# A two-layer graph kernel: subtractions moved from GpSimd to VectorE, ranks kept, 36 buckets of 348 nodes instead of 39 of 324

## The chip, the cores and the metric

The kernel runs on one core of one Trainium2 chip. The metric is device time in microseconds, the median of several runs. The engines are TensorE (PE, matmuls, with PEld for its weight loads), VectorE (DVE), ScalarE (ACT), GpSimd (POOL) and SyncE (SP, which issues DMAs).

## The reference

There are 12500 nodes with 32 features and 400000 edges, sorted by destination. Two layers follow each other, each behind a layer norm with a ReLU.

```python
h = relu(layernorm(x))
# layer 0: a weighted Laplacian, summed by source node
diff = h[dst] - h[src]
x = x + segment_sum(edge_weight[:, None] * diff, src, 12500)
h = relu(layernorm(x))
# layer 1: messages by relation, with attention, summed by destination node
msg = einsum('eb,ebo->eo', w_comp[etype], einsum('ei,bio->ebo', h[src], weight))
x_hat, y_hat = h[src] @ A1_w.T + A1_b, h[dst] @ A2_w.T + A2_b + rel_emb[etype]
a = tanh(relu(sum(x_hat * y_hat, -1) / sqrt(32)))
nei = segment_sum(a[:, None] * msg, dst, 12500)
curr = h[src[last edge of each destination]] @ self_loop_weight
x = x + relu(where(in_degree > 0, nei + curr, 0))
```

## The kernel before

The edges are cut into `S` = 125 lists of `SE` = 3200 consecutive edges, each of `TS` = 25 chunks of 128. As the edges are sorted by destination, the destinations of one list lie in a window of 128 nodes. Sources are anywhere, so layer 0, which sums by source, needs a second order. The nodes are cut into `NB` buckets of `BN` nodes (`SORTED` = 39 gives `BN` = 324; `BN` is a multiple of 12), and each list puts its edges into a slot of the bucket of their source. A bucket has `SLOTS` = 128 slots per list. If one had more, the flag `unfit` sends all engines to a general path with an indirect gather and scatter per chunk. The program has four stages.

**Start** (to 259 us): loads, layer norm, turned index columns.

**Lists** (259 to 1193 us), 125 turns. VectorE marks each edge's bucket (`bucket_hots`, L1599, 25 x 40 columns, `NBP` being `NB` rounded up to even). TensorE counts and ranks; VectorE picks the rank of each edge in its bucket (L1617, reduced by L1620 into `rank`), copies it doubled to `rank_now` (L1623), keeps the largest in `rank_max` (L1624), and marks slots (`hot_space`, L1626). `payload_hots` (L1608, five instructions) spreads what each edge carries over its bucket's column. TensorE moves the payload into slots (`fill_slots`, L1224). Each turn works on its own list and on the marks of the next. After the last one `rank_max` is reduced (L1641) and the flag is made.

**Buckets** (1193 to 2786 us). Loop over `NB` buckets, inside it over 6 batches `q` of 21 lists (the last of 20). For a batch:

1. SyncE spreads the slot rows over all partitions (L610), VectorE turns them to one-hot `at_slot` in place (`slot_windows`, L1717, issued three batches ahead);
2. TensorE picks the destination rows with three matmuls per list (`pick_rows`, L1244), two batches ahead;
3. ScalarE multiplies by the edge weights into `value` (`values`, L994), 21 instructions;
4. `value` is f32, and its upper 16 bits, read as bf16, are its first part. GpSimd subtracts: second = value - high(value), third = second - high(second) (`lower_parts`, L844 and L846, 128 x 21 x 33 elements, or 20 x 33);
5. VectorE compares node numbers with the slots' (`node_hots`, L1726, in `RUNS` = 3 runs of 7 lists, 7 x `BN` elements, two kinds of size since the last batch is short);
6. TensorE adds the three parts into `lap_ps` (`add_values`, L1257, one matmul per list with `BN` columns). Run r of VectorE's next batch waits until run r of this one is added, since the buffer is shared.

Buffers of `value` and `at_slot` are three deep; the first of `value` is a view of `sq_space`. When a bucket is full, ScalarE copies it (L1002), TensorE turns it (`turn_sums`, L1266, behind batch 0 of the next bucket), and it is stored to `lap_rows`. A final load of `lap_rows` brings all sums back.

**Edge turns** (2900 to 6811 us): layer 1, 125 turns. In each GpSimd gathers 25 x 128 source rows (`gather_turn`, L827).

The order on each engine is written out by hand; engines meet by semaphores. The wait that the buckets' subtractions have is this one, and the adding of batch q waits for `s_parts`:

```python
pool.wait_ge(s_value, batches(k, q) + (1 + 2))   # L842
...
pe.wait_ge(s_parts, batches(k, q) + 1)           # L1252
```

Of the kernel before, what the change touches and what calls it, by code (L numbers as in the profile page):

```python
# [5 lines left out]
ALU = mybir.AluOpType  # L6
ACT = mybir.ActivationFunctionType
AX_X = mybir.AxisListType.X
F32 = mybir.dt.float32
I32 = mybir.dt.int32  # L10
U32 = mybir.dt.uint32
BF16 = mybir.dt.bfloat16

P = 128
# [15 lines left out]
SORTED = 39  # L30
# [52 lines left out]
def gnn_kernel(nc, x, src, dst, edge_type_86, edge_weight, L1_gnn_weight, L1_gnn_w_comp,  # L83
# [36 lines left out]
    assert HALF <= 256 and 2 * PER_BANK >= TS and NB * BN <= NT and NB * BN >= NP and len(BATCH) == BATCHES and BS * F <= 1024  # L120
# [8 lines left out]
    lap_rows = nc.dram_tensor("lap_rows", ((NB + 1) * BN, M1), F32).ap()  # L129
# [17 lines left out]
    with ExitStack() as ctx:  # L147
# [151 lines left out]
        def in_lists(name, shape, dt=F32):  # L299
            return list_time.enter_context(nc.sbuf_tensor(name, shape, dt))  # L300
# [12 lines left out]
        rank = in_lists("rank", [P, TS], BF16)  # L313
        rank_max = in_lists("rank_max", [P, TS])
# [206 lines left out]
        def _(sp):  # L521
            with nc.allow_non_contiguous_dma(reason="small weights"):
# [20 lines left out]
                sp.dma_start(u_dram[NP:NT, :], zeros.bitcast(BF16)[:, 0:3 * M1]).then_inc(s_tails, 16)  # L543
                sp.dma_start(h0_parts[NP:NT, :], zeros.bitcast(BF16)[:, 0:3 * F]).then_inc(s_tails, 16)
# [33 lines left out]
                sp.wait_ge(s_tails, 48)  # L578
# [162 lines left out]
        def _(pool):  # L741
# [25 lines left out]
            pool.wait_ge(s_tails, 48)  # L767
# [70 lines left out]
            def lower_parts(k, q):  # L838

                a, e = BATCH[q]  # L840
                n, v, high = e - a, value[q % 3], value_high[q % 3]
                pool.wait_ge(s_value, batches(k, q) + (1 + 2))  # L842
                pool.sem_inc(s_gate, 1)
                nc.gpsimd.tensor_tensor(v[:, 0:n, 1, :], v[:, 0:n, 0, :], high[:, 0:n, 0:M1, 1], ALU.subtract).then_inc(s_second, 1)  # L844
                pool.wait_ge(s_second, batches(k, q) + 1)
                nc.gpsimd.tensor_tensor(v[:, 0:n, 2, :], v[:, 0:n, 1, :], high[:, 0:n, M1:2 * M1, 1], ALU.subtract).then_inc(s_parts, 1)  # L846

            with pool.If(unfit == 0):
                with pool.Fori(0, NB) as k:
                    for q in range(BATCHES):  # L850
                        lower_parts(k, q)
# [608 lines left out]
        def _(dve):  # L1460
# [101 lines left out]
            dve.wait_ge(s_tails, 48)  # L1562
# [10 lines left out]
            nc.vector.memset(rank_max[:], 0.0).then_inc(s_v, 1)  # L1573
# [8 lines left out]
            steps.n += 10  # L1582
# [30 lines left out]
            def list_turn(i, after):  # L1613
# [4 lines left out]
                dve.wait_ge(s_picked, i + (1 + ONE))  # L1618
                with nc.allow_low_precision(reason="one rank and zeros"):
                    nc.vector.tensor_reduce(rank[:], picks, AX_X, ALU.add).then_inc(s_ranked, 1)  # L1620
                dve.wait_ge(s_ranked, i * 2 + 1)
                dve.wait_ge(s_permuted, i + ONE)
                nc.vector.tensor_copy(rank_now[:], rank[:].unsqueeze(2).broadcast_to([P, TS, 2])).then_inc(s_ranked, 1)  # L1623
                nc.vector.tensor_tensor(rank_max[:], rank_max[:], rank[:], ALU.max)  # L1624
# [16 lines left out]
            steps.done(nc.vector.tensor_reduce(over[:], rank_max[:], AX_X, ALU.max))  # L1641
# [76 lines left out]

            def node_hots(k, q, r):
# [11 lines left out]
            def bucket_turn(k, last=False):  # L1731
                for q in range(BATCHES):
                    if not (last and q + 3 >= BATCHES):
                        slot_windows(k, q + 3)
                    for r in range(RUNS):
                        node_hots(k, q, r)
# [60 lines left out]
            with dve.If(unfit == 0):  # L1797
# [198 lines left out]
```

## Time and profile before

| What | us |
|---|---|
| Median of 3 runs | 6813.48 (6813.42 to 6813.73) |
| Profiled execution, its own time | 6812.81 |
| Span in the profile | 6811.0 |
| VectorE busy | 4687.6 (69%) |
| TensorE busy | 4431.5 (65%) |
| GpSimd busy | 3931.8 (58%) |
| ScalarE busy | 1635.6 (24%) |
| Mean granted clock of TensorE | 0.77 of full speed |

The chain that ended last is by GpSimd 40% (the gathers of L827), issue 28% and VectorE 25%. These are averages over stages that have different limits; the rows further down are by stage. "Issue" is time in which an engine waited for nothing that the profile shows.

### The profile page before, as it was taken

Reading aid. Unit: us, or ns where it says so; the run is one execution under the profiler, and the core shown is the slowest. Engines: PE = TensorE matmul, PEld = TensorE weight load, DVE = VectorE, ACT = ScalarE, POOL = GpSimd, SP = SyncE. Lnnn points to the kernel's source line nnn. Section 1 sums busy time; section 2 is a strip of 40 time slices with the busy share of each in tenths; the row PEclk is TensorE's granted clock in tenths of the full one; section 3 lists DMA queues with packets and bytes.
Section 4 is the critical chain, followed back from the end, with each engine's and each line's share of the span. In section 5 each row is a group of like instructions: output and inputs, shape, how many; then the busy total and the mean of one; then the engine's idle time right before and its main releaser. Section 6 shows DMA issues by size and latency. Waiting matters only on the chain.

```text
span 6811.0 us, 161779 instructions
## 1 busy us (share of the span) xinstructions
PE 4431.5 (65%) x62016; PEld 3286.1 (48%) x62016; DVE 4687.6 (69%) x5815; ACT 1635.6 (24%) x7049; POOL 3931.8 (58%) x3626
## 2 busy tenths in 40 slices
PE   1467676777887777566666666666666666666665
PEld 1455555666666666444444444444444444444443
DVE  2999999999999999654545555554545555454554
ACT  2222222666666666200000000000000000000000
POOL 0000000655665555577777777777777777777775
PEclk9788888999999999666666666666666666666666
DMA  4000000222222222200000000000000000000001
GB/s 177 17 5 5 5 5 21 102 101 101 103 99 101 101 101 101 70 14 15 14 14 15 14 15 14 15 14 14 15 14 15 14 15 14 14 15 14 15 14 31
DMA packets 210402, 266.34 MB, mean 39 GB/s; under 512 B 126762, under 2 KB 176891, under 8 KB 207425
## 3 DMA queue, kind: packets, MB, share of 16 engines
q1 hardware_dynamic: 108675, 197.35, 8.4%
q0 software_dynamic: 101680, 68.38, 5.0%
q8 instruction: 27, 0.44, 0.0%
q14 instruction: 20, 0.16, 0.0%
HBM read 230.45 MB, written 35.04 MB: 39 GB/s over the span
## 4 chain that ended last, share of the span: by engine, by line
POOL 40%; issue 28%; DVE 25%; PE 2%; another core or an unknown queue 1%; ACT 1%; DMA 1%; DVEq 0%; POOLq 0%; ACTq 0%; SPq 0%
POOL rows_x L827 40%; DVE node_hot L1726 11%; DVE hot_space L1608 6%; DVE rank L1620 2%; DVE at_slot L1717 1%; DVE sq_space L1617 1%; DVE sq_space L1599 1%; PE bank L1257 1%; DVE rank_max L1624 0%; ACT value L994 0%; PE bank L1348 0%; DVE coef_at L1788 0%; PE bank L1284 0%; PE bank L1244 0%
## 5 line engine op out<-in xcount | busy, mean ns | idle before, releaser
L827 POOL DMA_INDIRECT rows_x<-h,idx x3125 | 2972.5, 951 | 1004.9 <-issue 994.3
L1766 DVE TENSOR_TENSOR pair<-rows_x,bank 128x330 f32<-128x330 f32 x375 | 165.2, 442 | 1756.1 <-PE bank L1298 933.2
L1284 PE MATMUL bank<-key_rows,ident 125*128 125x512 bf16 x1750 | 917.4, 551 | 681.8 <-DVE at_dst L1744 570.6
L1726 DVE TENSOR_TENSOR node_hot<-node_no,node_now 128x2268 bf16<-128x2268 bf16 (+1 forms) x702 | 1333.3, 1951 | 0.0
L844 POOL TENSOR_TENSOR sq_space<-sq_space 128x693 f32<-128x693 f32 x78 | 172.3, 2209 | 1509.9 <-ACT sq_space L994 1509.9
L1284 PEld LDWEIGHTS bank<-key_rows,ident 125*128 (+1 forms) x1750 | 219.6, 130 | 1370.3 <-DVE at_dst L1744 919.3
L1311 PE MATMUL bank<-coef_at,rows_x 128*32 128x119 f32 x6250 | 368.9, 404 | 710.6 <-DVE coef_at L1788 710.6
L1257 PE MATMUL bank<-node_hot,value 128*99 128x324 bf16 x3237 | 557.9, 317 | 206.2 <-DVE node_hot L1726 197.0
L1311 PEld LDWEIGHTS bank<-coef_at,rows_x 128*32 128x32 f32 x6250 | 317.4, 171 | 733.1 <-issue 730.3
L994 ACT ACTIVATE value<-bank,value 128x32 f32<-128x32 f32 x3237 | 592.0, 353 | 155.9 <-PE bank L1244 155.5
L1043 ACT COPY z_sb<-bank 128x476 f32<-128x476 f32 x250 | 134.5, 538 | 2034.0 <-PE bank L1311 2034.0
L1744 DVE TENSOR_SCALAR at_type<-bank,part 86x512 bf16<-86x512 f32 x875 | 559.4, 684 | 83.1 <-PE bank L1284 61.1
L1744 DVE TENSOR_SCALAR at_dst<-bank,part 128x512 bf16<-128x512 f32 x875 | 560.2, 688 | 19.7 <-PE bank L1284 8.2
L1257 PEld LDWEIGHTS bank<-node_hot,value 128*99 128x99 bf16 x3237 | 388.3, 131 | 337.7 <-DVE node_hot L1726 295.2
L1296 PE MATMUL bank<-rel_parts,at_type 86*128 86x49 bf16 x9375 | 537.5, 192 | 1.0 <-DMA u_window<-u_parts 1.0
L1298 PE MATMUL bank<-u_window,at_dst 128*128 128x33 bf16 x9375 | 530.5, 182 | 0.0
L1296 PEld LDWEIGHTS bank<-rel_parts,at_type 86*128 86x128 bf16 x9375 | 481.3, 100 | 44.4 <-issue 43.3
L1298 PEld LDWEIGHTS bank<-u_window,at_dst 128*128 128x128 bf16 x9375 | 494.2, 101 | 0.0
L1323 PE MATMUL bank<-wblock,z_sb 128*49 128x128 f32 x4250 | 491.1, 274 | 0.7 <-ACT z_sb L1043 0.7
L1224 PE MATMUL bank<-hot_space 128*128 128x200 bf16 x3125 | 380.8, 294 | 150.2 <-DVE hot_space L1626 150.2
L1323 PEld LDWEIGHTS bank<-wblock,z_sb 128*49 128x49 f32 x4250 | 459.3, 124 | 5.4 <-issue 1.1
L844 POOL TENSOR_TENSOR value<-value 128x693 f32<-128x693 f32 (+1 forms) x156 | 266.7, 1709 | 295.8 <-ACT value L994 295.8
(203 smaller groups left out, 6511.9 us busy)
## 6 DMA issues: line engine op xcount, KB each, us to landing
at_slot<-slot_rows SPq DMA_DIRECT2D x195, 672.0 KB, 3.8
rows_x<-h,idx POOLq DMA_INDIRECT x3125, 2.3
at_slot<-slot_rows SPq DMA_DIRECT2D x39, 640.0 KB, 3.8
lap_sums<-node_rows POOLq DMA_DIRECT2D x5, 1633.5 KB, 27.9
nei_sums<-node_rows POOLq DMA_DIRECT2D x5, 1584.0 KB, 40.7
h<-hn SPq DMA_DIRECT2D x2, 1568.0 KB, 5.2
u_window<-u_parts SPq DMA_DIRECT2D x125, 24.8 KB, 1.7
windows<-h_parts SPq DMA_DIRECT2D x125, 24.0 KB, 1.7
```

The lines of the kernel that those rows point to most:

```text
L827: nc.gpsimd.indirect_dma_start(rows_x[:, i.b, t, 0:F], None, h1_dram, bass.IndirectOffsetOnAxis(ap=idx[:, i.b, t:t + 1], axis=0)).then_inc ...
L844: nc.gpsimd.tensor_tensor(v[:, 0:n, 1, :], v[:, 0:n, 0, :], high[:, 0:n, 0:M1, 1], ALU.subtract).then_inc(s_second, 1)
L994: ins = nc.scalar.mul(v[:, j, 0, 0:F], pick_ps[q % 2][j // 16][:, j % 16 * F:(j % 16 + 1) * F], v[:, j, 0, F:M1])
L1257: ins = nc.tensor.matmul(lap_ps[0:PARTS, 0:BN], value_high[q % 3][:, j, :, 1], node_hot[:, r, j - r * RUN, :], start=a + j == 0, stop=a + ...
L1284: nc.tensor.matmul(spread_ps[n % 2][0:rows, 0:e - a], ident16[0:S, i.ds()].broadcast_to([S, rows]), key_rows[0:S, q, a:e], start=True, sto ...
L1296: nc.tensor.matmul(uv_ps[p][:, o:o + MS], types_t, rel_parts[:, q, :], start=q == 0, stop=False)
L1298: ins = nc.tensor.matmul(uv_ps[p][:, o:o + M1], keys, u_window[:, i.b, q * M1:(q + 1) * M1], start=False, stop=q == 2)
L1311: ins = nc.tensor.matmul(z_ps[c // 4][j * F:(j + 1) * F, (c % 4) * ZC:(c % 4 + 1) * ZC], rows_x[:, i.b, t, 0:F], coef_at[:, t, :, :].rearr ...
L1323: ins = nc.tensor.matmul(r_ps[0:KD * KD, 0:P], z_sb[:, b, :, :].rearrange("p c d -> p (c d)"), wblock[:, b, :], start=b == 0, stop=b == KB ...
L1608: ins = nc.vector.tensor_tensor(pay_hot[:, i.b, :, j, :].rearrange("p t (b c) -> p t b c", c=2), bucket_hot[:, i.b, :, :].rearrange("p t ( ...
L1726: nc.vector.tensor_tensor(node_hot[:, r, 0:n, :].rearrange("p s (m c) -> p s m c", c=2), node_no[:].rearrange("p (m c) -> p m c", c=2).uns ...
L1744: nc.vector.tensor_scalar(to[:, i.b, a:e], spread_ps[n % 2][0:rows, 0:e - a], part[0:rows, 0:1], None, ALU.is_equal).then_inc(s_compared, 1)
```

## The change

The two subtractions of each batch leave GpSimd's program, and VectorE makes them, interleaved with its node hots: behind the first hot of batch q comes the second part of batch q + 1, behind the second hot its third part. `SORTED` goes from 39 to 36: `BN` = 348, `NB` = `NBP` = 36. The buckets then hold 12528 nodes, fewer than the padded 12544, so 16 rows of `lap_rows` are zeroed by one more DMA at the start. Each list's ranks are kept in `ranks_of`, and their maximum is taken once; L1624 and `rank_max` are gone.

```diff
-SORTED = 39
+SORTED = 36
...
+    TAILS = 64 if NB * BN < NP else 48
...
-        rank = in_lists("rank", [P, TS], BF16)
-        rank_max = in_lists("rank_max", [P, TS])
+        ranks_of = in_lists("ranks_of", [P, S, TS], BF16)
...
+                if NB * BN < NP:
+                    sp.dma_start(lap_rows[BN + NB * BN:BN + NP, :], zeros[0:NP - NB * BN, 0:M1]).then_inc(s_tails, 16)
...
-            def lower_parts(k, q):
-
-                a, e = BATCH[q]
-                n, v, high = e - a, value[q % 3], value_high[q % 3]
-                pool.wait_ge(s_value, batches(k, q) + (1 + 2))
-                pool.sem_inc(s_gate, 1)
-                nc.gpsimd.tensor_tensor(v[:, 0:n, 1, :], v[:, 0:n, 0, :], high[:, 0:n, 0:M1, 1], ALU.subtract).then_inc(s_second, 1)
-                pool.wait_ge(s_second, batches(k, q) + 1)
-                nc.gpsimd.tensor_tensor(v[:, 0:n, 2, :], v[:, 0:n, 1, :], high[:, 0:n, M1:2 * M1, 1], ALU.subtract).then_inc(s_parts, 1)
-
             with pool.If(unfit == 0):
-                with pool.Fori(0, NB) as k:
-                    for q in range(BATCHES):
-                        lower_parts(k, q)
...
+                rank = ranks_of[:, i.ds(), :].rearrange("p s t -> p (s t)")
                 with nc.allow_low_precision(reason="one rank and zeros"):
-                    nc.vector.tensor_reduce(rank[:], picks, AX_X, ALU.add).then_inc(s_ranked, 1)
+                    nc.vector.tensor_reduce(rank, picks, AX_X, ALU.add).then_inc(s_ranked, 1)
                 dve.wait_ge(s_ranked, i * 2 + 1)
                 dve.wait_ge(s_permuted, i + ONE)
-                nc.vector.tensor_copy(rank_now[:], rank[:].unsqueeze(2).broadcast_to([P, TS, 2])).then_inc(s_ranked, 1)
-                nc.vector.tensor_tensor(rank_max[:], rank_max[:], rank[:], ALU.max)
+                nc.vector.tensor_scalar(rank_now[:], rank.unsqueeze(2).broadcast_to([P, TS, 2]), 0.0, None, ALU.max).then_inc(s_ranked, 1)
...
-            steps.done(nc.vector.tensor_reduce(over[:], rank_max[:], AX_X, ALU.max))
+            steps.done(nc.vector.tensor_reduce(over[:], ranks_of[:].rearrange("p s t -> p (s t)"), AX_X, ALU.max))
...
+            def second_part(k, q):
+
+                k, q = of_batch(k, q)
+                n, v, high = BATCH[q][1] - BATCH[q][0], value[q % 3], value_high[q % 3]
+                dve.wait_ge(s_value, batches(k, q) + (1 + 2))
+                nc.vector.tensor_tensor(v[:, 0:n, 1, :], v[:, 0:n, 0, :], high[:, 0:n, 0:M1, 1], ALU.subtract).then_inc(s_second, 1)
+
+            def third_part(k, q):
+
+                k, q = of_batch(k, q)
+                n, v, high = BATCH[q][1] - BATCH[q][0], value[q % 3], value_high[q % 3]
+                dve.wait_ge(s_second, batches(k, q) + 1)
+                nc.vector.tensor_tensor(v[:, 0:n, 2, :], v[:, 0:n, 1, :], high[:, 0:n, M1:2 * M1, 1], ALU.subtract).then_inc(s_parts, 1)
...
-                    for r in range(RUNS):
-                        node_hots(k, q, r)
+                    more = not (last and q + 1 >= BATCHES)
+                    node_hots(k, q, 0)
+                    if more:
+                        second_part(k, q + 1)
+                    node_hots(k, q, 1)
+                    if more:
+                        third_part(k, q + 1)
+                    node_hots(k, q, 2)
...
                 slot_windows(0, 2)
+                second_part(0, 0)
+                third_part(0, 0)
                 with dve.Fori(0, NB - 1) as k:
```

On VectorE in the bucket loop, batch 0, before (the names behind "waits" are the semaphores):

```order
L1717 TENSOR_SCALAR at_slot<-at_slot,part 128x2688 [waits slot_rows_spread0]
L1723 ISA
L1724 ISA [waits slot_nodes_copied]
L1726 TENSOR_TENSOR node_hot<-node_no,node_now 128x2268 [waits node_sums_added]
L1724 REGISTER_ALU
L1726 TENSOR_TENSOR node_hot<-node_no,node_now 128x2268 [waits node_sums_added]
L1724 REGISTER_ALU
L1726 TENSOR_TENSOR node_hot<-node_no,node_now 128x2268 [waits node_sums_added]
```

And the same place now, with the line numbers of the changed kernel:

```order
L1705 TENSOR_SCALAR at_slot<-at_slot,part 128x2688 [waits slot_rows_spread0]
L1725 ISA
L1726 ISA [waits slot_nodes_copied]
L1728 TENSOR_TENSOR node_hot<-node_no,node_now 128x2436 [waits node_sums_added]
L1711 REGISTER_ALU
L1712 TENSOR_TENSOR value<-value 128x21x33 [waits slot_values_ready]
L1726 REGISTER_ALU
L1728 TENSOR_TENSOR node_hot<-node_no,node_now 128x2436 [waits node_sums_added]
L1718 REGISTER_ALU
L1719 TENSOR_TENSOR value<-value 128x21x33 [waits slot_values_second_part]
L1726 REGISTER_ALU
L1728 TENSOR_TENSOR node_hot<-node_no,node_now 128x2436 [waits node_sums_added]
```

Two subtractions stand between the three hots, the first with a wait for ScalarE's values; a hot has 168 elements more.

On VectorE in the first turn of the lists' loop, before:

```order
L1617 TENSOR_TENSOR sq_space<-sq_space 128x1000 [waits bucket_ranks_copied]
L1620 TENSOR_REDUCE rank<-sq_space 128x25 [waits bucket_ranks_picked]
L1621 ISA
L1622 REGISTER_ALU [waits slot_ranks_ready]
L1623 COPY rank_now<-rank 128x50 [waits slots_filled]
L1624 TENSOR_TENSOR rank_max<-rank_max,rank 128x25
L1625 REGISTER_ALU
L1626 TENSOR_TENSOR hot_space<-slot_no,rank_now 128x3200 [waits slot_ranks_ready]
```

And now:

```order
L1605 TENSOR_TENSOR sq_space<-sq_space 128x900 [waits bucket_ranks_copied]
L1609 ISA [waits bucket_ranks_picked]
L1609 TENSOR_REDUCE ranks_of<-sq_space 128x25
L1610 ISA
L1611 REGISTER_ALU [waits slot_ranks_ready]
L1612 TENSOR_SCALAR rank_now<-ranks_of 128x50 [waits slots_filled]
L1613 REGISTER_ALU
L1614 TENSOR_TENSOR hot_space<-slot_no,rank_now 128x3200 [waits slot_ranks_ready]
```

L1624 is gone, and the wait ahead of the reduction now stands on an address instruction of its own.

## Rows read from the trace of the kernel before

**Rows 1.** Stages: length, PE, PEld, DVE, ACT, POOL busy, PEclk, DMA share, GB/s.
```profile
259.00:1193.00 934.00, 637.52 (x9536) 530.53 (x9534) 906.78 (x1340) 256.56 (x871) 0.35 (x1) 0.85 0.03 8
1193.00:2786.00 1593.00, 1236.82 (x19591) 1016.58 (x19588) 1592.56 (x933) 1005.66 (x5396) 941.30 (x468) 0.96 0.27 99
2900.00:6811.00 3911.00, 2446.19 (x32084) 1660.85 (x32084) 2010.86 (x3355) 295.82 (x686) 2922.75 (x3082) 0.67 0.09 15
```

**Rows 2.** Group of GpSimd's gathers: count | busy, mean ns | idle before.
```profile
L827 POOL DMA_INDIRECT rows_x<-h,idx x3125 | 2972.5, 951 | 1004.9 <-issue 994.3 <-PE bank L1311 10.6
```

**Rows 3.** VectorE in order of time (start us, us), one bucket.
```profile
1501.82 0.91 DVE L1717 TENSOR_SCALAR at_slot<-at_slot,part 128x2688 bf16<-128x2688 bf16 x1
1502.65 6.13 DVE L1726 TENSOR_TENSOR node_hot<-node_no,node_now 128x2268 bf16<-128x2268 bf16 x3
...
1510.57 4.93 DVE L1726 TENSOR_TENSOR node_hot<-node_no,node_now 128x2268 bf16<-128x2268 bf16 x3
1515.41 0.91 DVE L1717 TENSOR_SCALAR at_slot<-at_slot,part 128x2688 bf16<-128x2688 bf16 x1
...
1542.74 0.91 DVE L1717 TENSOR_SCALAR at_slot<-at_slot,part 128x2688 bf16<-128x2688 bf16 x1
```

**Rows 4.** Line 1726 from 1502 to 1515: ns min/median/max, forms.
```profile
L1726 DVE TENSOR_TENSOR node_hot<-node_no,node_now x6: 1327/1878/2478, 1502.6 to 1514.2; 128x2268 bf16<-128x2268 bf16 x6
```

**Rows 5.** GpSimd in order of time, same bucket.
```profile
1510.01 1.79 POOL L846 TENSOR_TENSOR value<-value 128x660 f32<-128x660 f32 x1
1515.71 1.81 POOL L844 TENSOR_TENSOR sq_space<-sq_space 128x693 f32<-128x693 f32 x1 [3.92 <-ACT sq_space L994]
```

**Rows 6.** TensorE in order of time, same bucket.
```profile
1529.14 1.18 PE L1257 MATMUL bank<-node_hot,sq_space 128*99 128x324 bf16 x7 [1.23 <-DVE node_hot L1726]
1530.16 0.94 PE L1266 MATMUL bank<-three,lapT 99*108 99x33 f32 x6
1530.93 1.73 PE L1244 MATMUL bank<-windows,at_slot 128*128 128x32 bf16 x63
```

**Rows 7.** ScalarE in order of time, same bucket.
```profile
1532.79 3.84 ACT L994 ACTIVATE sq_space<-bank,sq_space 128x32 f32<-128x32 f32 x21 [2.03 <-PE bank L1244]
```

**Rows 8.** TensorE in a later bucket, one batch without an idle gap.
```profile
1783.98 3.13 PE L1257 MATMUL bank<-node_hot,value 128*99 128x324 bf16 x21
```

**Rows 9.** One bucket of the same stage, by window (columns as rows 1).
```profile
1787.00:1828.00 41.00, 32.31 (x500) 26.16 (x498) 41.00 (x24) 25.86 (x142) 26.86 (x14) 0.92 0.28 101
```

**Rows 10.** VectorE in order of time, one turn of the lists.
```profile
501.27 1.20 DVE L1620 TENSOR_REDUCE rank<-sq_space 128x25 bf16<-128x1000 bf16 x1
502.59 0.20 DVE L1623 COPY rank_now<-rank 128x50 bf16<-128x50 bf16 x1
502.71 0.18 DVE L1624 TENSOR_TENSOR rank_max<-rank_max,rank 128x25 f32<-128x25 f32 x1
502.83 1.83 DVE L1626 TENSOR_TENSOR hot_space<-slot_no,rank_now 128x3200 bf16<-128x3200 bf16 x1
504.57 3.03 DVE L1608 TENSOR_TENSOR hot_space<-sq_space,list_now 128x1000 bf16<-128x1000 bf16 x5
507.52 0.67 DVE L1599 TENSOR_TENSOR sq_space<-list_now,bucket_no 128x1000 bf16<-128x1000 bf16 x1
```

**Rows 11.** TensorE in the lists, at the lower clock; VectorE's next copy.
```profile
512.26 4.32 PE L1224 MATMUL bank<-hot_space 128*128 128x200 bf16 x25 [1.31 <-DVE hot_space L1626]
...
517.60 0.21 DVE L1623 COPY rank_now<-rank 128x50 bf16<-128x50 bf16 x1
```

**Rows 12.** Groups of VectorE in other sizes: busy, mean ns.
```profile
L1800 DVE TENSOR_TENSOR w_slots<-pay_space 128x4875 f32<-128x4875 bf16 x1 | 5.2, 5237 | 1.1 <-issue 1.1
...
L1901 DVE TENSOR_TENSOR u_wide<-u_wide,u_parts_sb 128x3234 f32<-128x3234 f32 x1 | 3.5, 3528 | 0.0
```

**Rows 13.** VectorE and TensorE after the last list.
```profile
1164.27 0.18 DVE L1641 TENSOR_REDUCE over<-rank_max 128x1 f32<-128x25 f32 x1
...
1168.34 0.19 PE L1360 MATMUL bank<-tri,odds 128*1 128x1 f32 x2
```

More of the change, by code:

```diff
@@ L119, in gnn_kernel @@
     PARTS = 3 * M1
-    assert HALF <= 256 and 2 * PER_BANK >= TS and NB * BN <= NT and NB * BN >= NP and len(BATCH) == BATCHES and BS * F <= 1024
+    TAILS = 64 if NB * BN < NP else 48
+    assert HALF <= 256 and 2 * PER_BANK >= TS and NB * BN <= NT and NB * BN >= N and len(BATCH) == BATCHES and BS * F <= 1024
     assert all(RUN * (RUNS - 1) < e - a for a, e in BATCH) and C3 <= P and BN <= 512 and PAYS * NBP <= 512
@@ L128, in gnn_kernel @@
     lap_sums = [nc.dram_tensor(f"lap_sums{c}", (NT, F + 1), F32).ap() for c in range(GT)]
-    lap_rows = nc.dram_tensor("lap_rows", ((NB + 1) * BN, M1), F32).ap()
+    lap_rows = nc.dram_tensor("lap_rows", (BN + max(NB * BN, NP), M1), F32).ap()
     h0_parts = nc.dram_tensor("h0_parts", (NT, 3 * F), BF16).ap()
@@ L577, in _ @@
                 sp.wait_ge(s_splitd, 16)
-                sp.wait_ge(s_tails, 48)
+                sp.wait_ge(s_tails, TAILS)
                 def list_moves(i):
@@ L766, in _ @@
             pool.wait_ge(s_wst, FIRST)
-            pool.wait_ge(s_tails, 48)
+            pool.wait_ge(s_tails, TAILS)
             for c in range(GT):
@@ L1561, in _ @@
             dve.wait_ge(s_wst, FIRST)
-            dve.wait_ge(s_tails, 48)
+            dve.wait_ge(s_tails, TAILS)
             dve.wait_ge(s_lapst, FIRST)
@@ L1572, in _ @@
             nc.vector.memset(lapT[:], 0.0).then_inc(s_v, 1)
-            nc.vector.memset(rank_max[:], 0.0).then_inc(s_v, 1)
             nc.vector.memset(later_chunks[:, 0:TS], 0.0).then_inc(s_v, 1)
@@ L1581, in _ @@
             nc.vector.memset(dst_slots[:], 0.0).then_inc(s_v, 1)
-            steps.n += 10
+            steps.n += 9
             steps.done(nc.vector.tensor_tensor(three[:], ident[0:PARTS, 0:M1], ident[0:PARTS, M1:2 * M1], ALU.add))
```

## The prediction

> **What bounds the kernel now.** I read the stages first. The span falls into three long ones [rows 1]. In the edge turns (3911 us) GpSimd issues one gather after another: 951 ns busy and 0.32 us of issue before each, 1.27 us, 25 to a turn, so about 32 us a turn over 125 turns [rows 2]. That is the whole of this stage, its idle time is put down to issue and to nobody else, and no edit touches it. In the other two VectorE is the full engine: 907 of 934 us in the lists, 1592.6 of 1593 in the buckets. So I ask only what the change does to VectorE's stream in these two, and whether anything else comes to stand just behind it.
>
> In the buckets VectorE in order of time is the view to read [rows 3]. The same instruction (slot window, L1717) starts at 1501.82 and again at 1542.74, so a bucket takes 40.92 us and 39 of them 1595.9. In that time it does 18 node hots and 6 slot windows, without a gap. The node hots come in two kinds: 1.327 us and 2.478 us for the same 2268 elements [rows 4]. The piece at 1510.57 (three hots, 4.93 us) starts while GpSimd's subtraction of 1510.01 to 1511.80 is running; until the next subtraction at 1515.71 there is none [rows 5]. One slow and two fast hots make 2.43 + 2 x 1.33 = 5.09, less two overlaps of 0.08: it fits. A fast hot is a hot with GpSimd idle. By the starts, a fast instruction hands over 0.08 us before its own record ends (the window at 1501.82 lasts 0.91, the next row starts 0.83 later), so I price by start to start: 1.25 for 2268 elements, 0.83 for a window.
>
> Without GpSimd a bucket would be 17 x 1.247 + 1.08 (the last hot has 1944 elements) + 6 x 0.83 = 27.3 us. The measured 40.92 holds 13.7 us more, and GpSimd makes 12 subtractions per bucket: each costs VectorE 1.14 us today, though it is not VectorE that computes them.
>
> The Trainium skill, page "SBUF — State Buffer", section "Who interferes with whom", says that VectorE and GpSimd share one pair of ports, that whoever comes first holds it for a whole instruction while the other is blocked, and that no other engine and no DMA takes part. The trace agrees so far as it goes: a slow hot is longer by 1.15 us, which is a blocked wait and not a stretch of the whole.
>
> **The change, bucket stage.** (a) Both subtractions leave GpSimd: the 13.7 us per bucket go. (b) They come to VectorE, 12 per bucket, 693 elements (660 twice) in f32. No row has this size. Two f32 rows give the slope, (5237 - 3528) / (4875 - 3234) = 1.04 ns per element, and from 3234 elements down to 693 it leaves 0.88 us, of which 0.80 start to start [rows 12]. The row of 3234 also reads a bf16 part beside the f32, as these do. Per bucket 10 x 0.80 + 2 x 0.77 = 9.54 us. Bounds: 0.72 (693 elements at the slope, nothing fixed) and 0.92 (the full record and a 0.04 gap, if no overlap is had); over 432 subtractions that is -35 and +52 us. I take 0.80, since the overlap is in each fast row. (c) A hot grows from 2268 to 2436 elements. From 1.83 us at 3200 and 0.67 at 1000 [rows 10] a bf16 element costs 0.52 ns, so the hot becomes 1.415, 1.335 by starts; the short one of 2088 elements 1.15. (d) 36 buckets for 39.
>
> Per bucket: 17 x 1.335 + 1.15 + 6 x 0.83 + 9.54 = 38.4 us. All 36: 1381.3 us against 1595.9, so -214.6 us. The first pair of subtractions, ahead of the loop, is among the 432.
>
> The Trainium skill, page "VectorE: DVE Perf Modes", section "The DRAIN you can't avoid", says that the next VectorE operation does not start until the pipe has run empty. Taken alone, it would price a subtraction at its whole record, 0.08 more, 36 us over all, and the time at 6580. The rows show starts 0.08 before an end, so here I follow them; the page's section "Two Vector instructions with no wait between them" does let an unheld one start earlier.
>
> **The new wait.** VectorE now waits for ScalarE's values of batch q+1, behind the first hot of turn q, and all later hots stand behind that wait; TensorE and the copies of ScalarE wait for those. Is it free? Values q+1 need the picks of q+1, which TensorE does after its last run of turn q-2. From the end of that turn's last hot: handover 0.05, the run 1.02 (1529.14 to 1530.16) grown to 1.10, pick to ScalarE's start 1.86, values 3.84, handover some 0.2: 7.05 us [rows 6, 7]. VectorE gets there after one turn (0.83 + 3 x 1.335 + 2 x 0.80 = 6.44) and 2.17 of the next: 8.6 us. Slack 1.6, once per bucket only 0.8, where the turned sums (0.77 us) come between. The wait is priced at nothing; its cover is VectorE's own turn. TensorE needs 3.13 us for 21 matmuls back to back [rows 8], 3.36 with wider ones, and 1.73 for picks: 5.1 in a turn of 6.4. ScalarE's 1006 of 1593 us leave room too. The third part waits only for the second, which ended a hot earlier.
>
> **The lists.** The columns per chunk of edges shrink from 40 to 36: seven bf16 instructions (L1599, L1617, five L1608) lose 100 elements each, 7 x 0.052 = 0.364 us, and the reduction L1620 loses 100 at 1.04, 0.104. A turn loses 0.468, 125 turns 58.5 us. L1624 is removed. It starts 0.12 before L1626, but L1626 waits for L1623, whose record ends at 502.79, and starts 0.04 after that: L1624 filled a wait [rows 10]. I price it at 0; the bound below is 125 x 0.12 = 15 us. L1623 changes from a copy to a maximum with 0 on the same 50 elements: no difference. The reduction now writes to a row picked by the turn, and the order shows an address instruction that carries the wait. The gap ahead of L1623, where such instructions stand too, is 0.12 (501.27 + 1.20 to 502.59), that ahead of L1626 is 0.04; so 0 to 0.08 more a turn, I take 0.04: +5 us. Is VectorE still last? TensorE's fill of the slots at its lower clock ends at 516.58, and the copy that needs it starts at 517.60 [rows 11]. 1.0 us of slack against 0.47.
>
> **Small ones.** The reduction for the largest rank now reads 3125 elements, 3.4 us instead of 0.18, but TensorE comes to the sum of the flags only at 1168.34, while 1164.27 + 3.4 + 0.4 is 1168.1: hidden, by the last fill of the slots (3.2 us if that cover were gone) [rows 13]. Two weight sums lose 375 elements each, -0.8 us. The extra DMA at the start is one of many that nobody waits for at that point, and GpSimd's edge turns have the same instructions as before. The zeroed tail row replaces nodes that no bucket holds.
>
> **The sum.** -214.6 - 58.5 + 5.0 - 0.8 = -268.9. The profiled execution took 6812.81 us (span 6811.0), so 6544; the median of the runs, 6813.48, is 0.01% from it.
>
> **The rivals.**
> 1. VectorE waits for the values after all. For: in a bucket such as that of 1787 the granted clock is 0.92 [rows 9], which is 16% of it, 6.6 us, at 1.2 GHz rather than 2.4; TensorE's work in it comes up to 3.3 us late, against 1.6 of slack. Against: that much late work in one piece is rare, and the stage's mean is 0.96. At most 1.7 us x 36 = 61 us: up to 6605. Chance 0.10.
> 2. In the lists another engine or a chain holds the turn at 7.47: 6544 + 58.5 = 6602. Against: the slack above. 0.04.
> 3. L1624's 0.12 us is real: 6529. 0.06.
> 4. Subtractions without overlap, 0.92 each: 6596. 0.03.
> 5. It doesn't do what it says: hots are slow from something else than GpSimd (ScalarE or DMA on the same memory). Then a bucket is 40.92 + 1.57 (wider hots) + 9.54 = 52.0 us, 36 make 1873, +277, and with the lists' -54 it is 7036, slower. It decides from the point where fewer than 6.2 of the 13.7 us come back. Against it is that slow hots stand beside GpSimd's rows, and fast ones between them. 0.03. The port rule quoted above, which keeps all others out, speaks the same way.
> 6. The clock of TensorE falls. At 1.2 GHz its turn is 10.2 us, above VectorE's 6.4; if all turns were so, 36 x 6 x 10.2 = 2203 us, 7366 in all. It turns the result from 71 of 216 turns on, a mean clock of 0.84 in the stage; it is 0.96 now, and the change makes TensorE idle less. 0.02.
> Beyond these, a bucket may hold only 128 edges of one list, or the kernel takes its general path with a gather and a scatter per column of edges. Counted over the reference's own inputs, the fullest bucket of 348 nodes holds 121 (122 for 324 nodes), so this is out.
>
> **The numbers.** Forecast 0.72; rivals 0.10, 0.04, 0.06, 0.03, 0.03, 0.02. The range runs from 6515, between rival 3 and the cheap end of the subtractions, to 6605, which takes in rivals 1, 2 and 4. A measurement of this kernel can tell about 0.2%, 14 us. All but rivals 5 and 6 are faster by far more: faster 0.94, same 0.01, slower 0.05.
>
> **What would show it.** In the changed profile: node hots of one kind, 1.41 to 1.42 us; subtractions of 0.88; a bucket of 38.4 us on VectorE with no idle time ahead of L1712 (if there is some, rival 1); a list turn near 7.04 us; the edge turns unchanged within a few us. Wrong would be: hots still in two kinds, idle time of VectorE by ScalarE's values in most turns, or a granted clock under 0.9 in the buckets.

## The result, and the profile after

The changed kernel takes 6547.8 us (median of 4 runs, 6544.7 to 6548.5), the kernel before in the same session 6813.6. The ratio is 0.9609, with a 95% interval of 0.9592 to 0.9626. The profiled execution has a span of 6545.1 us against 6811.0, so 265.9 us to account for; the forecast had 268.9. A second session of the same kernel gave 6548.0 and 0.9611 (0.9596 to 0.9626).

Read the stages first, as in [rows 1]. This is the view by stage of the changed kernel (length, busy times of PE, PEld, DVE, ACT, POOL, granted clock, DMA share, GB/s):

```profile
259.00:1130.00 871.00, 609.53 (x9342) 527.10 (x9338) 838.42 (x1206) 242.06 (x842) 0.00 (x0) 0.83 0.03 5
1130.00:2520.00 1390.00, 1123.64 (x18211) 904.20 (x18211) 1380.70 (x1300) 926.69 (x5003) 0.00 (x0) 0.99 0.29 107
2640.00:6545.00 3905.00, 2435.45 (x32076) 1655.83 (x32075) 2004.02 (x3346) 294.72 (x684) 2917.74 (x3076) 0.67 0.09 15
```

The lists and the buckets are shorter, the edge turns are not. VectorE is still the full engine of the buckets, GpSimd has nothing to do in them, and TensorE's granted clock there is 0.99 instead of 0.96. The groups of the page say the same of single instructions (count | busy, mean ns | idle before):

```profile
L829 POOL DMA_INDIRECT rows_x<-h,idx x3125 | 2972.5, 951 | 1005.1 <-issue 993.7
...
L1728 DVE TENSOR_TENSOR node_hot<-node_no,node_now 128x2436 bf16<-128x2436 bf16 (+1 forms) x648 | 910.7, 1406 | 0.0
```

The gathers are those of [rows 2] to the nanosecond, and the mean of the node hots is 1406 ns where it was 1951, without idle time before them. Whether there is still a second kind of hot, as in [rows 4], shows in the view of one line (durations in ns, min/median/max), here for L1728:

```profile
L1728 DVE TENSOR_TENSOR node_hot<-node_no,node_now x648: 1227/1415/1433, 1147.4 to 2518.7; 128x2436 bf16<-128x2436 bf16 x162
```

The largest is 1433. The minimum is the short hot of the last run, 2088 elements. VectorE in order of time (start us, us) shows a bucket as it now is; it answers to [rows 3]:

```profile
1503.92 0.88 DVE L1705 TENSOR_SCALAR at_slot<-at_slot,part 128x2560 bf16<-128x2560 bf16 x1
1504.72 1.42 DVE L1728 TENSOR_TENSOR node_hot<-node_no,node_now 128x2436 bf16<-128x2436 bf16 x1
1506.05 0.88 DVE L1712 TENSOR_TENSOR sq_space<-sq_space 128x693 f32<-128x693 f32 x1
1506.84 1.42 DVE L1728 TENSOR_TENSOR node_hot<-node_no,node_now 128x2436 bf16<-128x2436 bf16 x1
1508.18 0.88 DVE L1719 TENSOR_TENSOR sq_space<-sq_space 128x693 f32<-128x693 f32 x1
...
1542.17 0.88 DVE L1705 TENSOR_SCALAR at_slot<-at_slot,part 128x2560 bf16<-128x2560 bf16 x1
```

From 1503.92 to 1542.17 a bucket takes 38.25 us. A subtraction holds VectorE for 0.79 (1506.05 to 1506.84), a hot for 1.34. The waits of VectorE from 1140 to 2540 us (waiter <- awaited: us in all, times, longest) are these, and there are no others:

```profile
DVE hn L1842 <- DMA tb<-lap_rows: 13.0, 1, 13.0
DVE sq_space L1712 <- ACT sq_space L983: 2.3, 1, 2.3
DVE at_slot L1705 <- DMA at_slot<-slot_rows: 1.9, 2, 1.2
```

L1712 waits once, for the first pair ahead of the loop, and never in the loop.

A turn of the lists, VectorE in order of time; it answers to [rows 10]:

```profile
500.15 1.09 DVE L1609 TENSOR_REDUCE ranks_of<-sq_space 128x900 bf16 x1
501.37 0.21 DVE L1612 TENSOR_SCALAR rank_now<-ranks_of 128x50 bf16 x1
501.61 1.83 DVE L1614 TENSOR_TENSOR hot_space<-slot_no,rank_now 128x3200 bf16<-128x3200 bf16 x1
503.35 2.77 DVE L1596 TENSOR_TENSOR hot_space<-sq_space,list_now 128x900 bf16<-128x900 bf16 x5
506.04 0.62 DVE L1587 TENSOR_TENSOR sq_space<-list_now,bucket_no 128x900 bf16<-128x900 bf16 x1
506.58 0.62 DVE L1605 TENSOR_TENSOR sq_space<-sq_space 128x900 bf16<-128x900 bf16 x1
507.34 1.09 DVE L1609 TENSOR_REDUCE ranks_of<-sq_space 128x900 bf16 x1
```

From reduction to reduction this turn takes 7.19 us; the mean of the 124 turns between the slot marks is 7.13, against 7.50 before.

The balance, measured between the same marks of both traces (a slot mark is the start of the instruction that marks slots, `hot_space` from `slot_no`):

| Piece | before, us | after, us | difference |
|---|---|---|---|
| start, to the first slot mark | 232.7 | 230.3 | -2.4 |
| lists, first to last slot mark (124 turns) | 929.7 | 884.3 | -45.4 |
| last slot mark to first node hot | 30.9 | 32.8 | +1.9 |
| first node hot to the final load's user | 1606.4 | 1385.5 | -220.8 |
| rest | 4011.3 | 4012.2 | +0.9 |

The fourth piece is the buckets: 39 x 40.92 = 1595.9 against 36 x 38.25 = 1377.0, -218.9. The first piece is no effect of the change: in the traces of all versions it lies between 230.1 and 232.7, and in a second trace of the changed kernel it is 232.3.

### The profile page after: what moved, and what is told of

Its sections match the earlier page's. It is cut to its first block, busy times and chain, and to the rows that moved or that the text cites. A ratio compares the mean times of both kernels' runs of the same rounds, so it can differ in the third digit from the quotient of the medians.

```text
span 6545.1 us, 157262 instructions
## 1 busy us (share of the span) xinstructions
PE 4284.7 (65%) x60498; PEld 3167.5 (48%) x60498; DVE 4407.5 (67%) x6049; ACT 1542.5 (24%) x6632; POOL 2990.1 (46%) x3158
## 4 chain that ended last, share of the span: by engine, by line
POOL 41%; DVE 28%; issue 25%; PE 2%; another core or an unknown queue 1%; ACT 1%; DVEq 1%; DMA 1%; POOLq 0%; SPq 0%; ACTq 0%
POOL rows_x L829 41%; DVE node_hot L1728 9%; DVE hot_space L1596 5%; DVE ranks_of L1609 2%; DVE value L1719 2%; DVE value L1712 2%; DVE at_slot L1705 2%; DVE sq_space L1605 1%; DVE sq_space L1587 1%; DVE sq_space L1719 1%; DVE sq_space L1712 1%; DVE rank_now L1612 0%; DVE coef_at L1796 0%; PE bank L1273 0%
## 5 line engine op out<-in xcount | busy, mean ns | idle before, releaser
L1728 DVE TENSOR_TENSOR node_hot<-node_no,node_now 128x2436 bf16<-128x2436 bf16 (+1 forms) x648 | 910.7, 1406 | 0.0
L1246 PE MATMUL bank<-node_hot,value 128*99 128x348 bf16 x2988 | 521.7, 315 | 153.2 <-DVE node_hot L1728 153.2
L983 ACT ACTIVATE value<-bank,value 128x32 f32<-128x32 f32 x2988 | 546.5, 354 | 151.9 <-PE bank L1233 151.6
L1246 PEld LDWEIGHTS bank<-node_hot,value 128*99 128x99 bf16 x2988 | 345.0, 126 | 286.3 <-DVE node_hot L1728 235.8
L1213 PE MATMUL bank<-hot_space 128*128 128x180 bf16 x3125 | 364.7, 291 | 151.1 <-DVE hot_space L1614 151.1
L1796 DVE TENSOR_TENSOR coef_at<-coef,bank 128x2975 f32<-128x2975 f32 x125 | 406.6, 3253 | 15.6
```

The costliest lines, as they stand in the source:

```text
L983: ins = nc.scalar.mul(v[:, j, 0, 0:F], pick_ps[q % 2][j // 16][:, j % 16 * F:(j % 16 + 1) * F], v[:, j, 0, F:M1])
L1213: ins = nc.tensor.matmul(pay_ps[:, 0:PAYS * NBP], slot_hot[:, t, :], pay_hot[:, i.b, t, :, :].rearrange("p j b -> p (j b)"), start=t == 0, ...
L1246: ins = nc.tensor.matmul(lap_ps[0:PARTS, 0:BN], value_high[q % 3][:, j, :, 1], node_hot[:, r, j - r * RUN, :], start=a + j == 0, stop=a + ...
L1728: nc.vector.tensor_tensor(node_hot[:, r, 0:n, :].rearrange("p s (m c) -> p s m c", c=2), node_no[:].rearrange("p (m c) -> p m c", c=2).uns ...
L1796: nc.vector.tensor_tensor(coef_at[:], coef[:].unsqueeze(3).broadcast_to([P, TS, KB, KD]), rank_hot.unsqueeze(2).broadcast_to([P, TS, KB, K ...
```

## The experiments

The theory: a VectorE instruction that meets a subtraction of GpSimd stands still until that is over; this is most of the gain, and the bucket count is the rest. The ranks that are kept bring nothing. The rivals: the gain is the bucket count alone; hots are slow from other traffic on the memory; the blocking needs the same data; it lasts only a fixed time; or a hot that meets a subtraction runs at half its speed. All diffs are against the changed kernel. In each of three sessions the kernel before ran on the same chip, and ratios are against it.

**One part at a time.** Three kernels each keep one part of the change, and a fourth leaves one out. The first has 39 buckets and the old ranks, so that only the subtractions have moved:

```diff
-SORTED = 36
+SORTED = 39
...
-                    nc.vector.tensor_reduce(rank, picks, AX_X, ALU.add).then_inc(s_ranked, 1)
+                    nc.vector.tensor_reduce(rank[:], picks, AX_X, ALU.add).then_inc(s_ranked, 1)
...
-                nc.vector.tensor_scalar(rank_now[:], rank.unsqueeze(2).broadcast_to([P, TS, 2]), 0.0, None, ALU.max).then_inc(s_ranked, 1)
+                nc.vector.tensor_copy(rank_now[:], rank[:].unsqueeze(2).broadcast_to([P, TS, 2])).then_inc(s_ranked, 1)
+                nc.vector.tensor_tensor(rank_max[:], rank_max[:], rank[:], ALU.max)
...
-            steps.done(nc.vector.tensor_reduce(over[:], ranks_of[:].rearrange("p s t -> p (s t)"), AX_X, ALU.max))
+            steps.done(nc.vector.tensor_reduce(over[:], rank_max[:], AX_X, ALU.max))
```

> 39 buckets and the old ranks; only the two subtractions go to VectorE. Port theory (each of GpSimd's subtractions costs VectorE 1.14 us, its own costs 0.79): a bucket is 17 x 1.247 + 1.08 + 6 x 0.83 + 9.5 = 36.8 us instead of 40.92, 39 make 1435 instead of 1596, so 6653 us. Rival, the slow hots have another cause (ScalarE or the DMAs): hots still in two kinds and 9.5 us more per bucket, 7185 us.

Measured: 6655.1 us, ratio 0.9760 (0.9745 to 0.9774). A bucket takes 36.69 us (1499.24 to 1535.93 between two windows of 2560 elements), and its hots are of one kind. Its group of hots, and in the next fence the same group in the kernel before:

```profile
L1730 DVE TENSOR_TENSOR node_hot<-node_no,node_now 128x2268 bf16<-128x2268 bf16 (+1 forms) x702 | 922.4, 1315 | 0.0
```

```profile
L1726 DVE TENSOR_TENSOR node_hot<-node_no,node_now 128x2268 bf16<-128x2268 bf16 (+1 forms) x702 | 1333.3, 1951 | 0.0
```

The second has 36 buckets, the old ranks, and the subtractions on GpSimd again:

```diff
+            def lower_parts(k, q):
...
+                pool.wait_ge(s_value, batches(k, q) + (1 + 2))
...
+                nc.gpsimd.tensor_tensor(v[:, 0:n, 1, :], v[:, 0:n, 0, :], high[:, 0:n, 0:M1, 1], ALU.subtract).then_inc(s_second, 1)
+                pool.wait_ge(s_second, batches(k, q) + 1)
+                nc.gpsimd.tensor_tensor(v[:, 0:n, 2, :], v[:, 0:n, 1, :], high[:, 0:n, M1:2 * M1, 1], ALU.subtract).then_inc(s_parts, 1)
...
-                    node_hots(k, q, 0)
-                    if more:
-                        second_part(k, q + 1)
-                    node_hots(k, q, 1)
-                    if more:
-                        third_part(k, q + 1)
-                    node_hots(k, q, 2)
+                    for r in range(RUNS):
+                        node_hots(k, q, r)
```

> 36 buckets of 348; subtractions on GpSimd and ranks as before. Port theory: a bucket is 17 x 1.335 + 1.15 + 4.98 + 12 x 1.14 = 42.5 us, 36 make 1530 (-66); a list turn loses 0.468 us, 125 make -58.5; 6688 us. Rival, time goes by elements alone with no cost per bucket (36 x 348 is nearly 39 x 324): the bucket stage unchanged, 6754 us.

Measured: 6691.2 us, 0.9811 (0.9796 to 0.9826). Of the traces' difference 58.0 us lie in the lists, whose marks have 36 columns instead of 40, and 70.2 in the buckets. The two kinds of hots are back, in the view of the line:

```profile
L1743 DVE TENSOR_TENSOR node_hot<-node_no,node_now x648: 1231/2385/2570, 1135.8 to 2657.3; 128x2436 bf16<-128x2436 bf16 x162
```

The third has 39 buckets and the subtractions on GpSimd, the diff above with `SORTED = 39`, and keeps the ranks as the change does.

> 39 buckets, subtractions on GpSimd; only the ranks are kept as in the change (L1624 gone, the reduction to a row picked by the turn). Theory: L1624 filled a wait and its removal gives nothing, the wait on an address instruction costs 0.10 us a turn, the long reduction 0.7: +13 us, 6827. Rival, L1624's 0.12 us comes back: -15 + 13, so 6812, or 6799 without a cost of the address instruction.

Measured: 6833.0 us, 1.0019 (1.0010 to 1.0028): slower than before by little, but clear of its interval. From first to last slot mark it takes 942.4 us against 929.7, 0.10 us a turn. VectorE in order of time:

```profile
503.00 0.67 DVE L1618 TENSOR_TENSOR sq_space<-sq_space 128x1000 bf16<-128x1000 bf16 x1
503.81 1.20 DVE L1622 TENSOR_REDUCE ranks_of<-sq_space 128x1000 bf16 x1
505.14 0.21 DVE L1625 TENSOR_SCALAR rank_now<-ranks_of 128x50 bf16 x1
```

Between the end of the product (503.67) and the start of the reduction lie 0.14 us. The fourth is the change without the ranks: the first diff but for its two lines on `SORTED`.

> The changed kernel with the old ranks (L1624 back, fixed row). Theory: 125 x 0.10 us of gap and 0.7 us come back, 6535 us, faster than the change. Rival, L1624 costs its 0.12 us: 6550 or more.

Measured: 6541.8 us, 0.9595 (0.9582 to 0.9608). That interval overlaps that of the whole change; the trace tells them apart. First to last slot mark takes 871.7 us, 12.6 less, and VectorE in order of time shows where:

```profile
504.93 0.62 DVE L1607 TENSOR_TENSOR sq_space<-sq_space 128x900 bf16<-128x900 bf16 x1
505.59 1.10 DVE L1610 TENSOR_REDUCE rank<-sq_space 128x25 bf16<-128x900 bf16 x1
506.72 0.20 DVE L1613 COPY rank_now<-rank 128x50 bf16<-128x50 bf16 x1
506.84 0.18 DVE L1614 TENSOR_TENSOR rank_max<-rank_max,rank 128x25 f32<-128x25 f32 x1
506.96 1.83 DVE L1616 TENSOR_TENSOR hot_space<-slot_no,rank_now 128x3200 bf16<-128x3200 bf16 x1
```

The reduction starts 0.04 after the product (505.55 to 505.59), and L1616 starts 0.04 after the copy ends (506.92), although L1614 stands between them. What follows from the four: the subtractions give 2.4%, the 36 buckets 1.9% (the narrower lists and the fewer turns of the bucket loop together), the ranks cost 0.2%. Added up that is -4.1%, together they give -3.9%, since three buckets fewer are worth less when each is cheaper (3 x 38.25 against 3 x 42.4).

**What blocks.** Three kernels put other work on GpSimd beside each batch, on a buffer `idle` that nobody reads; all of the kernel's own work stays. First, two f32 subtractions of 693 elements, whose operands are constants, unrelated to anything that VectorE touches there:

```diff
+        idle = sb("idle", [P, 21 * M1])
...
+            def idle_parts(k, q):
...
+                pool.wait_ge(s_value, batches(k, q) + (1 + 2))
...
+                for j in range(2):
...
+                    nc.gpsimd.tensor_tensor(idle[:].rearrange("p (s f) -> p s f", f=M1), tri[:, 0:M1].unsqueeze(1).broadcast_to([P, 21, M1]), ident[:, 0:M1].unsqueeze(1).broadcast_to([P, 21, M1]), ALU.subtract).then_inc(s_idle, 1)
```

> The changed kernel, and GpSimd makes two subtractions of 693 f32 elements per batch on data of its own (a constant tile to a tile nobody reads), 432 in all. Port theory (a GpSimd instruction that reads holds up VectorE for its own length, whatever the data): 12 x 1.14 us per bucket, +492, 7040 us, hots of 1.42 and of about 2.6 us. Rival (the old cost came from sharing the tile value, or from its strides): 6548 us, hots of one kind.

Measured: 7215.3 us, 1.0572 (1.0551 to 1.0594), two runs. VectorE and, in the next fence, GpSimd in order of time:

```profile
1501.65 2.31 DVE L1721 TENSOR_SCALAR at_slot<-at_slot,part 128x2560 bf16<-128x2560 bf16 x1
1503.89 2.90 DVE L1744 TENSOR_TENSOR node_hot<-node_no,node_now 128x2436 bf16<-128x2436 bf16 x1
1506.71 2.35 DVE L1728 TENSOR_TENSOR sq_space<-sq_space 128x693 f32<-128x693 f32 x1
```

```profile
1496.90 6.39 POOL L850 TENSOR_TENSOR idle<-tri,ident 128x693 f32<-128x693 f32 x1 [9.10 <-ACT value L999]
1503.46 2.05 POOL L850 TENSOR_TENSOR idle<-tri,ident 128x693 f32<-128x693 f32 x1 [0.18 <-POOL idle L850]
```

So it blocks with unrelated data, and not hots alone: window, hot and subtraction are each longer by 1.43 to 1.48 us. The hot of 1503.89 ends at 1506.79. Less its own 1.42 that is 1505.37, and GpSimd's subtraction beside it ends at 1505.51: the hot begins its work as GpSimd's instruction ends. The kernel before shows the same, counted over its whole bucket loop: 468 VectorE instructions are long, by 1.04 to 1.16 us, for 468 subtractions of GpSimd; 388 of them are hots and 80 are slot windows. All but one of them end at their own length, less 0.12 to 0.19, behind the end of a subtraction.

The size was off: 1.14 a piece had been expected. From the first node hot to the final load's user the trace is longer by 637.6 us than that of the change, over 432 subtractions 1.48. These have broadcast operands; that this is why they hold on longer was not tried. The rest of the time lies mostly in the edge turns, where a gather takes 960 ns instead of 951, and no run shows why.

The record of a GpSimd instruction is no measure of what it blocks. The one of 1496.90 lasts 6.39 us, and VectorE starts and ends four instructions of usual length inside it before the window of 1501.65 has to wait. 70 of the 432 are like that. Why VectorE goes first there, though it came later, was not tried.

Second, one GpSimd subtraction of twice the length in place of two (1386 elements, `idle` and so the result in bf16). If VectorE waits for a whole instruction, a hot that meets it should be longer by about two prices.

> As the first extra, but one GpSimd subtraction of 1386 elements per batch instead of two of 693 (bf16 result). Lock theory (VectorE is blocked until GpSimd's instruction ends): slow hots of up to 1.42 + 2.3 = 3.7 us, fewer of them, +490 us or so again, 7040. Rival (an overlapped hot runs in a mode half as fast, whatever the other's length): no hot over 2.75 us, and with one or two hots touched per instruction +290 to +580.

Measured: 7218.0 us, 1.0576 (1.0555 to 1.0598), two runs, the same sum in half as many pieces. The view of the line, and then one piece in order of time:

```profile
L1744 DVE TENSOR_TENSOR node_hot<-node_no,node_now x648: 1231/1415/4408, 1155.3 to 3161.8; 128x2436 bf16<-128x2436 bf16 x162
```

```profile
1507.65 4.39 DVE L1744 TENSOR_TENSOR node_hot<-node_no,node_now 128x2436 bf16<-128x2436 bf16 x1
```

4.39 is 1.42 and 2.97. The wait grows with GpSimd's instruction, so the rival of a fixed time falls, and so does the one of half the speed, by which no hot could be over 2.84.

Third, two GpSimd fills with zero of 693 elements, which write and read nothing: `nc.gpsimd.memset(idle[:], 0.0)` in place of the subtraction.

> As before it, but GpSimd fills its tile (memset of 693 elements, about 0.7 us each) and reads nothing. If only reads collide with VectorE's second input: hots stay at 1.42 us, and only slot windows (one input, the fastest mode) can be held up; at most a few of 6 per bucket by 0.7 us, so 6548 to 6620 us. Rival, any GpSimd access holds up VectorE: 12 x 0.7 us per bucket, +300, 6850 us.

Measured: 6559.3 us, 0.9611 (0.9590 to 0.9630), two runs, the same as the change. The hots are untouched, and of the fills some are longer. Views of the two lines, and then a long fill and, in a fence of its own, the window that it met:

```profile
L1744 DVE TENSOR_TENSOR node_hot<-node_no,node_now x648: 1234/1433/1469, 1147.9 to 2519.1; 128x2436 bf16<-128x2436 bf16 x162
```

```profile
L850 POOL MEMSET idle<- x432: 677/679/1226, 1145.6 to 2513.2; 128x693 f32 x144
```

```profile
1173.51 0.96 POOL L850 MEMSET idle<- 128x693 f32 x1 [4.63 <-ACT value L999]
1174.63 0.68 POOL L850 MEMSET idle<- 128x693 f32 x1 [0.15 <-POOL idle L850]
```

```profile
1172.95 0.91 DVE L1721 TENSOR_SCALAR at_slot<-at_slot,part 128x2688 bf16<-128x2688 bf16 x1
```

The window ends at 1173.86, the fill at 1174.47, 0.61 later: it had stood still while the window ran. The next fill, beside a hot, takes 0.68. All 71 long fills met a window and end 0.61 or 0.62 behind it, and none of the 290 that met no window is long. So the blocking goes both ways, and whether it happens depends on the pair: a fill never holds up a hot, but a window holds up a fill.

The Trainium skill, page "SBUF — State Buffer", section "Who interferes with whom", says that a VectorE instruction with two inputs in SBUF contends with a GpSimd instruction that reads SBUF, but not with one that only writes, while VectorE's fastest copy-like modes contend with any. The hots and subtractions of the first two kernels and the hots of the third agree with the one, the slot windows of all three with the other, if a window is such an instruction, which no run shows.

**How much of a pair must move.** The third part back on GpSimd, with the second left on VectorE:

```diff
+                pool.wait_ge(s_second, batches(k, q) + 1)
...
+                nc.gpsimd.tensor_tensor(v[:, 0:n, 2, :], v[:, 0:n, 1, :], high[:, 0:n, M1:2 * M1, 1], ALU.subtract).then_inc(s_parts, 1)
...
-                    if more:
-                        third_part(k, q + 1)
```

> Half of the move: second part on VectorE, third part back on GpSimd. Port theory: 216 subtractions cost 1.14 instead of 0.79 us of VectorE's time, +76 us on the change, 0.9720 of the kernel before, and the first kernel's third of the way by count: costs add up. Rival (a single GpSimd instruction per batch falls into gaps or beside slot copies and costs little): under 0.965.

Measured: 6639.6 us, 0.9745 (0.9730 to 0.9760), and in the same session 0.9611 (0.9596 to 0.9626) for the change, 91 us less. 76 had been expected. In the traces 77.5 us lie between the first node hot and the final load's user and 17.6 behind it, where a gather takes 957 ns instead of 951; no run shows why. VectorE and, in the next fence, GpSimd in order of time:

```profile
1507.08 0.87 DVE L1723 TENSOR_TENSOR sq_space<-sq_space 128x693 f32<-128x693 f32 x1
1507.87 3.72 DVE L1739 TENSOR_TENSOR node_hot<-node_no,node_now 128x2436 bf16<-128x2436 bf16 x2
```

```profile
1508.12 2.37 POOL L846 TENSOR_TENSOR sq_space<-sq_space 128x693 f32<-128x693 f32 x1 [4.42 <-DVE sq_space L1723]
```

The second hot of this pair is the short one of 2088 elements (1.23 us by itself), so the two take 3.72 instead of 2.57, which is 1.15 more. A bucket takes 40.40 us; 40.40 - 38.25 is 0.36 for each of the six third parts, which did cost 0.79 on VectorE: on GpSimd each costs VectorE 1.15.

**How much slack the new wait has.** The second part, with its wait, is moved ahead of the slot window and the first hot, 2.17 us earlier in VectorE's order:

```diff
-                    if not (last and q + 3 >= BATCHES):
-                        slot_windows(k, q + 3)
                     more = not (last and q + 1 >= BATCHES)
-                    node_hots(k, q, 0)
                     if more:
                         second_part(k, q + 1)
+                    if not (last and q + 3 >= BATCHES):
+                        slot_windows(k, q + 3)
+                    node_hots(k, q, 0)
```

> The second part of batch q + 1 stands ahead of the slot window and the first hot of turn q, 2.17 us earlier, nothing else changed. By the measured chain (last hot to pick 1.14, pick to ScalarE 1.86, values 3.84, some 0.1: 6.9 us) VectorE now waits: a turn is at least 6.9 instead of 6.38, and once per bucket 0.8 more by the turned sums: 6 x 0.5 + 0.8 = 3.9 us per bucket, +140, 6688 us, with idle time ahead of the second part put down to ScalarE. Rival (the values come with several us to spare, the slack of 1.6 was wrong): 6548.

Measured: 6657.6 us, 0.9755 (0.9739 to 0.9771), 1.46% above the change's ratio, 100 us, where 140 had been expected. Its waits (VectorE, 1140 to 2700 us):

```profile
DVE sq_space L1712 <- ACT sq_space L983: 49.8, 39, 2.3
DVE value L1712 <- ACT value L983: 40.3, 72, 2.3
```

111 of 216 second parts wait, 90 us in all. So the chain over TensorE and ScalarE is real and near: 0.83 + 1.34 us of work ahead of the wait cover it everywhere, and without them half of the batches pay.

**Further along the same way.** 35 buckets of 360 nodes, with the old ranks:

```diff
-SORTED = 36
+SORTED = 35
```

> Old ranks and 35 buckets of 360 nodes (the fullest holds 126 edges of one list on these inputs, of 128 slots). A hot of 2520 elements is 0.044 us longer: a bucket 39.0 instead of 38.25 us, 35 make 1365 instead of 1377: -12 us on the version with old ranks and 36 buckets, 0.9578 of the kernel before; lists unchanged, since 35 is rounded up to 36 columns. Rival (a bucket's fixed work is not VectorE's): no gain, 0.9595.

Measured: 6523.2 us (6520.1 to 6526.1), 0.9575 (0.9562 to 0.9588). The change, in the same session and run again, has 0.9611 (0.9596 to 0.9626), so this version is faster than both kernels. Against the 36 buckets with the old ranks (0.9595, another session) the intervals overlap; the traces have 10.9 us less from the first node hot to the final load's user, 12 had been expected. Counted over the reference's inputs, its fullest bucket holds 126 of 128 slots of a list, and one of 372 nodes would hold 133. That is the end of this way.

## Why the prediction was right

- **The bound.** "GpSimd idle, a hot is fast" held: one kind of hot, 1.415 us as priced. Rival 5, that something else slows them, falls by the first kernel, and the kernels with extra work on GpSimd show the mechanism by itself.
- **The price of a subtraction.** 0.80 start to start was forecast, 0.79 measured; a bucket 38.37 against 38.25, all of them -214.6 against -218.9 (rival 4 falls).
- **The new wait** was priced at nothing and costs nothing (rival 1 falls). Its slack had been reckoned as 1.6 us in five of six batches and 0.8 in the sixth. The kernel with the earlier wait takes 2.17 away, and by that every batch should have waited, 0.7 on average; only 111 of 216 waited, 90 / 216 = 0.42 on average. So the slack was more than reckoned, over 2.17 in about half of the batches.
- **The lists.** The narrower marks were put at 58.5 us; without the ranks the lists are shorter by 58.0. L1624 at 0 is right (rival 3 falls): the old ranks, with it, leave no larger gap.
- **The kept ranks** are the term that was mis-sized, "I take 0.04: +5 us". The gap ahead of the reduction is 0.14 instead of 0.04, 0.10 more a turn, 12.8 us in 125. It is above the 0 to 0.08 that I had bounded from a pair of other rows. The buckets came out cheaper by 4.3 us, and the start by 2.4, which is only how traces differ there. That the sum is within 3 us is in part luck: errors of up to 8 us cancel.
- **The long reduction** was called hidden. The piece from the start of the last slot mark to the end of TensorE's sum of the flags did grow, from 6.12 to 6.86 us, but not by it. TensorE at the end of the changed lists, in order of time:

```profile
1116.57 3.91 PE L1213 MATMUL bank<-hot_space 128*128 128x180 bf16 x25 [3.53 <-DVE hot_space L1614]
1121.04 0.29 PE L1206 MATMUL bank<-ident,dst_slots 128*36 128x128 bf16 x1 [0.56 <-ACT pay_space L942]
1121.26 0.19 PE L1349 MATMUL bank<-tri,odds 128*1 128x1 f32 x2
```

and VectorE beside it:

```profile
1116.45 3.41 DVE L1629 TENSOR_REDUCE over<-ranks_of 128x1 f32<-128x3125 bf16 x1
1119.89 0.15 DVE L1630 TENSOR_SCALAR over<-over 128x1 f32<-128x1 f32 x1
1120.08 0.16 DVE L1631 TENSOR_TENSOR odds<-odds,over 128x1 f32<-128x1 f32 x1
```

VectorE is done at 1120.24, before the fill ends at 1120.48. The fill is what comes last, and it takes 3.91 us where the one before took 3.16: the same 25 matmuls with fewer columns. The view by window of the stretch (columns as in the view by stage) shows why, against the last but one fill:

```profile
1116.57:1120.48 3.91, 3.90 (x25) 3.54 (x25) 3.60 (x3) 0.00 (x0) 0.00 (x0) 0.50 0.00 0
1110.12:1112.24 2.12, 2.12 (x25) 1.90 (x25) 2.12 (x5) 0.00 (x0) 0.00 (x0) 1.00 0.02 4
```

The granted clock is 0.50, the 1.2 GHz level, and 1.00 one fill earlier. In the kernel before it was 0.70 over the last fill. TensorE had idled 3.53 us ahead of this one. The kernel with the old ranks, which has no long reduction, has the same piece (6.85 us) and the same last fill:

```profile
1106.28 3.91 PE L1214 MATMUL bank<-hot_space 128*128 128x180 bf16 x25 [3.54 <-DVE hot_space L1616]
```
- **The clock** (rival 6) went the other way, 0.96 to 0.99 in the buckets. Rival 2, another engine at 7.47 us a turn, falls with the lists' 58 us.
- **Two slips in the working**, neither of which enters the sum: 0.08 us over 432 subtractions is 34.6 us and not 36, and with 71 of 216 turns at the lower clock the stage's mean would be about 0.78 by time; 0.84 counts short and long turns alike.

## What to carry to other kernels

Two kinds of duration for one instruction are a question to ask of the trace: lay the other engines' rows beside the long ones. Work that was given to an engine to relieve the full one can cost the full one more (here 1.15 us) than doing it (0.79), if the two block each other; what counts is the full engine's time with it and without. And where an edit comes as a bundle, run its parts: here the ranks' part made the kernel slower by 0.2%, and a bundle without it and with one bucket fewer is the fastest version measured.

## What the runs showed of the hardware

- A GpSimd subtraction with operands in SBUF blocks one VectorE instruction that reads SBUF until it ends: 1.15 us for the kernel's own of 693 elements, 1.48 for one of 693 with constants, 2.97 for one of 1386. GpSimd's own records are longer (at least 1.35, 1.98 and 3.26 us). A GpSimd fill with zeros does not block a hot. The other way round, a slot window of VectorE blocks such a fill (0.96 and up to 1.23 us instead of 0.68).
- With the output's address picked by the turn, and the wait on an address instruction ahead of the operation, the gap between two VectorE operations is 0.14 us instead of 0.04. Which of the two makes it, the address instruction or the wait's place on it, was not separated. The size was not expected.
- An instruction that fits into a wait of its own engine is free: L1614 in the kernel with the old ranks, 0.12 us, 125 times.
